# Value projection between the quads of a state-space convolution, tokens ordered by channel, coefficients shared with GpSimd

## The chip, the cores and the metric

One core of a Trainium2 chip runs the whole program in one launch. The metric is the device time of an execution in microseconds (us). Engines are named as the profile names them: PE is TensorE (PEld its weight loads), DVE is VectorE, ACT is ScalarE, POOL is GpSimd and SP is SyncE, which here only issues DMAs.

## The reference, cut to what matters

The input x has 32 sequences (B) of 32 tokens (S) and 512 features (E). The first half of the computation is a state-space convolution over the features of each token, then grouped attention within each sequence. In the convolution the 32 tokens of a sequence are the channels, each with a kernel of its own of length 512.

```
A = -exp(log_A_real) + 1j*A_imag;  dtA = A * dt            # dt = exp(log_dt), 64 modes per channel
Ct = Cc * (exp(dtA) - 1) / A
K = 2 * einsum('hn,hnl->hl', Ct, exp(dtA * arange(L))).real   # 32 kernels of 512
y = causal_conv(u, K) + u * D;  y = y * (l < length)
qkv = y @ w_qkv.T                                          # 32 heads of 128, 8 key and value heads
x = x + softmax(causal(q k / sqrt(128))) v @ w_dense.T
x = x + lora_ffn(cached_attention(x))                      # the second half, untouched here
```

## The kernel before, in words

All large products are done in three passes on values split into a high and a low part (`three_pass`, with `_hi` and `_lo` tiles of type fp32r): hi x hi, hi x lo, lo x hi. ACT makes a high part by a copy, DVE the low part by a subtraction.

`ssm_conv` works on the 32 channels. DVE computes exponentials, angles (`angles(g)`, four groups of eight channels) and the coefficients `alpha` and `beta`; ACT computes magnitudes and sines; `finish(g)` on DVE multiplies them, and `kernels(g)` on PE makes eight kernels of 512 from them (`p_kern`). ACT evicts these, POOL adds the skip term, and SP stores them to `kpad` in HBM. From there SP loads for each channel a Toeplitz matrix, 128 x 512 with rows shifted by one element (`toep`, seven buffers, 256 KB each). `convolve(s)` multiplies it with the channel's reversed input `u_rev`, four matmuls in fp32 of 128 columns each, where zero chunks stand before the input. Per quad (four channels) DVE masks the outputs (`mask_outputs`), ACT and DVE split them into `y_hi` and `y_lo`. Tokens stand there as (sequence, channel).

`gqa` is a second block; between two blocks all engines meet. It first makes the values of all heads: 16 tiles `p_proj` of 128 tokens x 512 columns, 12 matmuls each, stationary y and moving weights, two PSUM buffers; ACT evicts them to `v_out`, SP stores them to `v_attn`. Then eight heads follow (`body`, one loop per engine): ten tiles of query and key, each 12 matmuls with stationary weights and moving y (512 columns, half of the sequences), scores, the softmax on DVE and ACT, values, and eight tiles of the output product of the head before. SP loads the next head's weights meanwhile.

What sets the order is the code itself: each engine runs its instructions as written and waits on semaphores. All DMAs named here are on SP's one queue, issued in order; an instruction that waits there holds all behind it. The second half (`cached_qkv`, `cached_attention`, `output_ffn`) follows in further blocks. One place in it matters below: the output product of the cached attention reads its moving operand as 16 sequences of 32 tokens out of rows of 128.

```
w_hi[:, slot, g, to], w_lo[:, slot, g, to],
o_hi[:, bs, gs], o_lo[:, bs, gs], g == 0, g == G - 1)      # bs: 16 sequences, gs: 32 of 128
```

Of the kernel before, what the change touches and what calls it, by code (L numbers as in the profile page):

```python
# [15 lines left out]
F32 = mybir.dt.float32  # L16
# [107 lines left out]
def accurate_exp(step, v, x, r, k, ki):  # L124

    step(v.tensor_scalar(x, x, -87.0, 88.0, ALU.max, ALU.min))
# [7 lines left out]
    step(v.tensor_scalar(ki, k, 127.0, None, ALU.add))  # L134
    step(v.tensor_scalar(ki, ki, 23, None, ALU.logical_shift_left))
# [11 lines left out]

HG = 8
GROUPS = S // HG
NA = ANG - 2  # L150
TOEP = 7
KERNELS_AFTER = {2: 5, 3: 11}


def ssm_conv(nc, io, cst, x_res, y_hi, y_lo, weights, space):

    with ExitStack() as ctx:
# [18 lines left out]
        u_rev = sb("u_rev", [P, 2 * EC - 1, S, B])  # L176
# [5 lines left out]
        y = space[:, 0:NPP, :, :].rearrange("p n h s -> p (n h s)").rearrange("p (c b s) -> p c b s", c=EC, b=B)  # L182
# [7 lines left out]
        zeros_out = sem("zeros_out")  # L190
        decay_ready = sem("decay_ready")
# [3 lines left out]
        ratio_ready = sem("ratio_ready")  # L195
        u_in = sem("u_in")
        u_cleared = sem("u_cleared")
# [17 lines left out]
        v_weights_lo = sem("v_weights_lo")  # L215
        hi_ready = sem("hi_ready")
        d_re, d_im = tmp[:, 4, :], tmp[:, 5, :]
        lstep = cst[:, C_LSTEP:C_LSTEP + NA]
        group = lambda a, g: a[:, g * HG:(g + 1) * HG]
        flat = lambda a: a.rearrange("p h n -> p (h n)")  # L220
        y_flat = y[:, :, :, :].rearrange("p c b s -> p c (b s)")

        v_pieces = lambda q: [((2 * q + i) // EC, (2 * q + i) % EC) for i in range(2)]
        four_heads = lambda a, q: a.rearrange("p c (b s) -> p (c b) s", s=S)[:, :, 4 * q:4 * q + 4]
# [6 lines left out]
        def _(sp):  # L231
# [4 lines left out]
            sp.dma_start(u_rev[:, EC - 1:, :, :].rearrange("p c s b -> p c (s b)"),  # L236
# [3 lines left out]
            sp.dma_start(x_res[:, :, :], io["xT"].rearrange("(c p) n -> p c n", p=P)).then_inc(x_in, 16)  # L240

            w_qkv = io["w_qkv_t"].rearrange("(c p) n -> p c n", p=P)
            for n in range(2):
                at = (HQ + HK) * D + n * E
                sp.dma_start(weights.raw[:, n, :, 0:E], w_qkv[:, :, at:at + E]).then_inc(v_weights_in, 16)

            sp.wait_ge(zeros_out, 16)

            def load(s_at, slot):

                win = kpad[bass.ds(s_at * (P + E) + 1, P + E - 1)]
                win = bass.AP(tensor=win.tensor, offset=win.offset, ap=[[1, P], [1, E]])
                sp.dma_start(toep[:, slot, :], win).then_inc(toep_in[slot], 16)

            for g in range(GROUPS):
                sp.wait_ge(kern_ready, g + 1)
                sp.dma_start(kp_rows[g * HG:(g + 1) * HG, P:P + E].rearrange("h (i j) -> i h j", i=I_STEPS),
                             group(kern, g)).then_inc(kern_out, 16)
                sp.wait_ge(kern_out, 16 * g + 16)
                for s in range(g * HG, (g + 1) * HG):  # L260
                    if s >= TOEP:
                        sp.wait_ge(conv_done, s - TOEP + 1)
                    load(s, s % TOEP)
# [3 lines left out]
        def _(pool):  # L267
            step = Chain(pool, pool_step)
            tt = nc.gpsimd.tensor_tensor
            n_re, n_im, norm, t0, t1 = (ratio[:, i, :] for i in range(5))  # L270
            a_re, aim, c_re, c_im = tmp[:, 6, :], modes[:, 2, :], modes[:, 3, :], modes[:, 4, :]
            nc.gpsimd.memset(u_rev[:, 0:EC - 1, :, :], 0.0).then_inc(u_cleared, 1)
            pool.wait_ge(modes_in, 16)
            pool.wait_ge(decay_ready, 1)
            step(tt(t0, a_re, a_re, ALU.mult))
            step(tt(t1, aim, aim, ALU.mult))
            step(tt(norm, t0, t1, ALU.add))
            pool.engine_nop().then_inc(norm_ready, 1)
            step(tt(t0, c_re, a_re, ALU.mult))
            step(tt(t1, c_im, aim, ALU.mult))  # L280
            step(tt(n_re, t0, t1, ALU.add))
            step(tt(t0, c_im, a_re, ALU.mult))
            step(tt(t1, c_re, aim, ALU.mult))
            tt(n_im, t0, t1, ALU.subtract).then_inc(ratio_ready, 1)
            pool.wait_ge(row_in, 32)
            for g in range(GROUPS):
# [4 lines left out]
        def _(act):  # L291
            act.wait_ge(cst_in, 16)
            act.wait_ge(decay_ready, 1)
            for h in range(S):
                ins = nc.scalar.activation(mag[:, h, :], lstep, ACT.Exp, scale=d_re[:, h:h + 1])
                if h % HG == HG - 1:
                    ins.then_inc(mag_ready, 1)
            act.wait_ge(step_angles_ready, 1)
            nc.scalar.activation(step_ang[:, :, :], step_ang[:, :, :], ACT.Sin).then_inc(step_sines_ready, 1)
# [6 lines left out]
            for g in range(GROUPS):  # L306
                act.wait_ge(angles_ready, g + 1)
                nc.scalar.activation(group(ang, g), group(ang, g), ACT.Sin).then_inc(sines_ready, 1)
                take_kernel(g)
            act.wait_ge(v_weights_in, 32)  # L310
            for q in range(S // 4):
                act.wait_ge(y_ready, q + 1)
                nc.scalar.activation(four_heads(y_hi[:, :, :], q), four_heads(y_flat, q), ACT.Copy).then_inc(hi_ready, 1)
                if q < EC:
                    for n, c in v_pieces(q):
                        nc.scalar.activation(weights.hi[:, n, c, 0:E], weights.raw[:, n, c, 0:E], ACT.Copy).then_inc(v_weights_hi, 1)

        @block.vector
        def _(v):
# [3 lines left out]
            step(v.tensor_copy(expo[:, 0:2, :], modes[:, 0:2, :]))  # L323
            accurate_exp(step, v, expo[:, 0:2, :], tmp[:, 0:2, :], tmp[:, 2:4, :], tmpi[:, 0:2, :])
            dt, ea, aim = expo[:, 0, :], expo[:, 1, :], modes[:, 2, :]
            a_re = tmp[:, 6, :]
            step(v.tensor_scalar(a_re, ea, -1.0, None, ALU.mult))
            step(v.tensor_tensor(d_re, a_re, dt, ALU.mult))
            v.tensor_tensor(d_im, aim, dt, ALU.mult).then_inc(decay_ready, 1)
            v.wait_ge(decay_ready, 1)  # L330
            v.wait_ge(cst_in, 16)
            for f in range(2):
                step(v.tensor_copy(step_ang[:, f, :], d_im))
# [1566 lines left out]
```

## Time and profile before

| | |
|---|---|
| median of 3 runs | 1679.85 us (1676.03 to 1679.92) |
| profiled execution | 1675.69 us, its span 1673.5 us |
| granted clock of PE | 0.993 in the mean |
| busy share of the span | PE 96%, PEld 84%, DVE 66%, ACT 56%, POOL 21% |
| DMA | 290.69 MB, 174 GB/s in the mean |

The span goes from the first to the last instruction; the execution's own time has 2.2 us more around it. A busy share is a mean over all stages: the first stage is as different from it as can be, since there PE starts late and waits for the other engines. "Idle before" gives the time for which an engine waited ahead of a row, and what ended it.

### The profile page before, as it was taken

To read this page: it belongs to the slowest core of one execution; us is meant where nothing else is said; L and a number is where in the kernel's file an instruction comes from. 1 tells how busy PE (TensorE), PEld (TensorE's weight loads), DVE (VectorE), ACT (ScalarE), POOL (GpSimd) and SP (SyncE) were. 2 spreads that over 40 slices of the span, in tenths; PEclk is the share of its full clock that TensorE was granted. 3 is DMA by queue.
4 is the path that set the end of the run, shared out by engine and by line. 5 is a ranking of instruction groups with operands and counts; after the bars stand their busy time and mean duration, and the time that the engine had idled before them with its cause. 6 is when DMAs were issued, how large, how long until landed. Compare 5 with 4: busy or idle time off the path is not lost.

```text
span 1673.5 us, 34167 instructions
## 1 busy us (share of the span) xinstructions
PE 1613.3 (96%) x10792; PEld 1404.3 (84%) x10792; DVE 1105.6 (66%) x2938; ACT 944.6 (56%) x2396; POOL 355.3 (21%) x370
## 2 busy tenths in 40 slices
PE   2899999999999999999989999999999999899998
PEld 2787888888888788888869999999999999877777
DVE  8405543454446657777768988989898898744443
ACT  3224323232322257667668999999999999712221
POOL 1000000000000146556532222223223222112210
PEclk9999999999999999999979999999999999999999
DMA  6621122201210333434568989998998998574301
GB/s 231 212 89 51 67 70 69 69 25 44 69 63 26 145 115 113 133 109 130 157 227 286 308 293 312 310 307 293 316 311 288 316 312 296 189 271 151 121 5 51
DMA packets 239311, 290.69 MB, mean 174 GB/s; under 512 B 18682, under 2 KB 182938, under 8 KB 239258
## 3 DMA queue, kind: packets, MB, share of 16 engines
q1 hardware_dynamic: 220826, 222.89, 40.4%
q0 software_dynamic: 18432, 67.12, 12.1%
q8 instruction: 30, 0.49, 0.1%
q14 instruction: 23, 0.19, 0.0%
HBM read 237.43 MB, written 50.41 MB: 172 GB/s over the span
## 4 chain that ended last, share of the span: by engine, by line
PE 63%; SPq 1%; DMA 1%; issue 0%; ACT 0%; DVE 0%; POOLq 0%; POOL 0%
PE p_val L1564 14%; PE p_turn L1543 7%; PE p_tile L452 5%; PE p_tile L450 5%; PE p_tile L451 5%; PE p_out L450 4%; PE p_out L452 4%; PE p_out L451 4%; PE p_score L450 4%; PE p_score L451 3%; PE p_score L452 3%; PE p_turn L1174 2%; PE p_score L1524 2%; PE p_val L1571 1%; PE p_val L1549 1%; SPq L879 1%
## 5 line engine op out<-in xcount | busy, mean ns | idle before, releaser
L1564 PE MATMUL p_val<-probs_t,vals 128*128 128x128 f32 x2048 | 274.5, 277 | 1.0 <-DMA vals<-in_v_pages,rows_now 1.0
L1564 PEld LDWEIGHTS p_val<-probs_t,vals 128*128 128x128 f32 x2048 | 249.5, 192 | 3.7 <-DMA vals<-in_v_pages,rows_now 1.4
L1480 DVE CUSTOM_DVE_ANT_0 probs<-p_score,mask 128x544 f32<-128x544 f32 x256 | 184.4, 720 | 50.7 <-issue 44.3
L1384 ACT ACTIVATE probs<-probs,low 128x544 f32<-128x544 f32 x256 | 190.4, 744 | 0.3 <-DVE low L1480 0.3
L1060 POOL TENSOR_TENSOR w_lo<-w_raw,w_hi 128x512 fp32r<-128x512 f32 x44 | 57.6, 1315 | 547.3 <-DVE w_hi L1098 530.8
L1469 DVE TENSOR_TENSOR wo_lo<-keys,wo_hi 128x544 fp32r<-128x544 f32 x224 | 162.4, 725 | 1.4 <-ACT wo_hi L1379 0.7
L450 PE MATMUL p_tile<-w_hi,y_hi 128*128 128x512 f32 x384 | 156.9, 409 | 2.4 <-PEq L463 2.4
L1392 ACT ACTIVATE probs_t<-p_turn 128x512 f32<-128x512 f32 x256 | 149.2, 583 | 17.3 <-PE p_turn L1543 17.2
L1379 ACT ACTIVATE wo_hi<-keys 128x544 fp32r<-128x544 f32 x224 | 145.6, 650 | 18.6 <-PE p_score L452 17.5
L1543 PE MATMUL p_turn<-cst,probs 128*128 128x128 f32 x1024 | 154.5, 274 | 0.7 <-ACT probs_t L1392 0.7
L450 PE MATMUL p_score<-wo_hi,q_hi 128*128 128x288 f32 x448 | 150.3, 336 | 0.8 <-DVE wo_lo L1469 0.4
L452 PE MATMUL p_tile<-w_hi,y_lo 128*128 128x512 f32 x384 | 150.9, 393 | 0.0
L451 PE MATMUL p_tile<-w_lo,y_hi 128*128 128x512 f32 x384 | 150.0, 391 | 0.0
L1331 POOL DMA_INDIRECT vals<-in_v_pages,rows_now x128 | 129.2, 1009 | 39.1 <-issue 31.2
L1489 DVE TENSOR_SCALAR probs<-probs,inverse 128x544 f32<-128x544 f32 x256 | 129.0, 504 | 9.1
L452 PE MATMUL p_score<-wo_hi,q_lo 128*128 128x288 f32 x448 | 130.3, 291 | 0.0
L451 PE MATMUL p_score<-wo_lo,q_hi 128*128 128x288 f32 x448 | 130.2, 291 | 0.0
L1039 ACT ACTIVATE squared<-p_tile 128x128 f32<-128x128 f32 x320 | 84.1, 277 | 78.2 <-PE p_tile L452 78.1
L450 PE MATMUL p_proj<-y_hi,w_hi 128*128 128x512 f32 x320 | 126.4, 395 | 0.2 <-DVE w_lo L689 0.2
L451 PE MATMUL p_proj<-y_lo,w_hi 128*128 128x512 f32 x320 | 124.7, 390 | 0.0
L1070 POOL TENSOR_TENSOR part_a<-part_a,part_b 128x512 f32<-128x512 f32 x80 | 103.4, 1292 | 99.8 <-DVE part_b L1140 97.4
L452 PE MATMUL p_proj<-y_hi,w_lo 128*128 128x512 f32 x320 | 124.5, 389 | 0.0
(210 smaller groups left out, 3595.2 us busy)
## 6 DMA issues: line engine op xcount, KB each, us to landing
keys<-in_k_pages SPq DMA_DIRECT2D x512, 128.0 KB, 5.1
qk_new<-x_res SPq DMA_DIRECT2D x80, 256.0 KB, 2.3
x_res<-qk_new SPq DMA_DIRECT2D x32, 512.0 KB, 6.9
o_new<-x_res SPq DMA_DIRECT2D x32, 512.0 KB, 5.4
w_raw<-in_w_vkq_t SPq DMA_DIRECT2D x12, 1024.0 KB, 5.7
w_raw<-in_w_qkv_t SPq DMA_DIRECT2D x10, 1024.0 KB, 7.9
toep<-kpad SPq DMA_DIRECT2D x32, 256.0 KB, 4.3
w_raw<-in_w_dense_t SPq DMA_DIRECT2D x8, 1024.0 KB, 5.3
```

The source lines that it names most:

```text
L450: pe.matmul(out, a_hi, b_hi, start=start, stop=False)
L451: pe.matmul(out, a_hi, b_lo, start=False, stop=False)
L452: return pe.matmul(out, a_lo, b_hi, start=False, stop=stop)
L1331: pool.indirect_dma_start(to, None, source, bass.IndirectOffsetOnAxis(ap=rows, axis=0)).then_inc(done, 16)
L1379: nc.scalar.activation(k_hi[:, i % 2, :].rearrange("p (n s) -> p n s", s=S), keys[slot][:, :, k, :], ACT.Copy).then_inc(k_hi_ready, 1)
L1384: nc.scalar.activation(probs[:, i % 8, :], probs[:, i % 8, :], ACT.Exp, bias=low[:, i % 4:i % 4 + 1], scale=-1.0, accum_out=total[:, i % 4 ...
L1392: nc.scalar.activation(probs_t[:, i % 2, :, :], p_turn[:, :, :], ACT.Copy).then_inc(turned_taken, 1)
L1469: v.tensor_tensor(k_lo[:, i % 2, :].rearrange("p (n s) -> p n s", s=S), keys[slot][:, :, k, :], k_hi[:, i % 2, :].rearrange("p (n s) -> p ...
L1480: v.tensor_tensor_reduce(out=probs[:, i % 8, :], in0=score_at(i % 2, slice(0, KEYS)), in1=mask[:, i // HK, :], scale=1.0, scalar=3e38, op0 ...
L1489: v.tensor_scalar(probs[:, i % 8, :], probs[:, i % 8, :], inverse[:, i % 4:i % 4 + 1], None, ALU.mult).then_inc(probs_ready, 1)
L1543: mm = pe.transpose(p_turn[:, n, :], probs[:, i % 8, n * P:(n + 1) * P], ident)
L1564: mm = pe.matmul(p_val[:, h, half * P:(half + 1) * P], vals[:, slot, c, k * D:(k + 1) * D], probs_t[:, i % 2, c, :], start=(c == 0 and hal ...
```

## The change

Values are no longer made in a pass of their own. The PSUM tiles `p_proj`, the tile `v_out` and their semaphores move to a class `Projection` that both blocks share, and PE makes the two value tiles of a quad right behind the next quad's convolution. For this the tokens of y are ordered as (channel, sequence): a quad is then 128 tokens in one run. Queries and keys are still made by halves of the sequences, so `half_columns` picks 32 runs of 16 columns as moving operand, and the eviction puts the columns back in the order of sequences (`by_token`). The values' rows in `v_attn` have the new order too, and a head's values are loaded by four DMAs of 32 partitions instead of one.

In the opening, POOL computes part of the coefficients and the exponential of the decay (`pool_exp`, 23 steps), which DVE did; `u_rev` has no zero chunks any more, and the four matmuls of a channel have 128, 96, 64 and 32 columns; the masks are made by POOL. ACT computes the magnitudes in three parts and splits the value weights earlier. On SP's queue the load of `x_res` (2 MB) moves behind the seventh Toeplitz load, the key weights into the opening, the query and output weights of head 0 ahead of load 15, and the stores of values between the loads. The last value tile's eviction and the second half of the query weights' split stay in `gqa`.

```diff
+    def keep_values(self, nc, act, i):
+
+        act.wait_ge(self.done, i + 1)
+        if i >= 2:
+            act.wait_ge(self.v_stored[i % 2], 16 * (i // 2))
+        nc.scalar.activation(self.v_out[:, i % 2, :], self.out[:, i % 2, :], ACT.Copy).then_inc(self.taken, 1)
...
+    def store_values(self, sp, i, v_attn):
+
+        t, n = i // 2, i % 2
+        sp.wait_ge(self.taken, i + 1)
+        sp.dma_start(v_attn[t * P:(t + 1) * P, n * E:(n + 1) * E], self.v_out[:, n, :]).then_inc(self.v_stored[n], 16)
...
+def by_token(p):
+
+    return p.rearrange("p (s b) -> p b s", s=S)
+
+
+def half_columns(y, c, hf):
+
+    return y[:, c, :].rearrange("p (s b) -> p s b", b=B)[:, :, hf * B // 2:(hf + 1) * B // 2]
...
+def pool_exp(step, p, x, src, r, k, ki):
...
+        step(p.tensor_scalar(r, k, -part, None, ALU.mult))
+        step(p.tensor_tensor(x, r, x, ALU.add))
+    step(p.tensor_scalar(r, x, EXP_TERMS[0], None, ALU.mult))
+    for term in EXP_TERMS[1:]:
+        step(p.tensor_scalar(r, r, term, None, ALU.add))
+        step(p.tensor_tensor(r, r, x, ALU.mult))
+    step(p.tensor_scalar(r, r, 1.0, None, ALU.add))
+    step(p.tensor_scalar(ki, k, 127.0, 2.0 ** 23, ALU.add, ALU.mult))
+    step(p.tensor_tensor(x, r, ki.bitcast(F32), ALU.mult))
...
-            sp.dma_start(x_res[:, :, :], io["xT"].rearrange("(c p) n -> p c n", p=P)).then_inc(x_in, 16)
...
+                    if s == TOEP:
+                        sp.dma_start(x_res[:, :, :], io["xT"].rearrange("(c p) n -> p c n", p=P)).then_inc(x_in, 16)
+                    if s == 2 * TOEP + 1:
+                        sp.wait_ge(v_weights_lo, EC)
+                        sp.dma_start(weights.raw[:, 0, :, 0:E], w_qkv[:, :, 0:E]).then_inc(project.w_in, 16)
+                        sp.wait_ge(v_weights_lo, 2 * EC)
+                        sp.dma_start(weights.raw[:, 1, :, 0:E],
+                                     io["w_dense_t"].rearrange("(m p) n -> p m n", p=P)[:, 0:G, :]).then_inc(project.wd_in, 16)
+                    if s >= 2 * TOEP + 1 and s % 4 == 3:
+                        store_quad((s - 2 * TOEP - 1) // 4)
+                    load(s)
+            for q in range(QUADS - 3, QUADS - 1):
+                store_quad(q)
+            project.store_values(sp, VT - 2, io["v_attn"])
...
+            pool_exp(step, nc.gpsimd, expo[:, 2, :], d_re[:, :], tmp[:, 4, :], tmp[:, 5, :], tmpi[:, 2, :])
+            pool.engine_nop().then_inc(growth_ready, 1)
...
+            magnitudes(2 * HG, 3 * HG)
+            take_kernel(0)
+            magnitudes(3 * HG, S)
...
+            for g in range(2, GROUPS):
+                sines(g)
+                split_high(g)
+                keep_values(2 * g - 2)
+                keep_values(2 * g - 1)
...
+                split_high(q)
+                keep_values(2 * q - 2)
+                keep_values(2 * q - 1)
+            act.wait_ge(project.w_in, 32)
+            act.wait_ge(project.done, VT - 1)
+            for c in range(EC):
+                hi = nc.scalar.activation(weights.hi[:, 0, c, 0:E], weights.raw[:, 0, c, 0:E], ACT.Copy)
+                hi.then_inc(q_hi_ready, 1) if c < LATE else hi.then_inc(project.w_hi_ready, 1) if c == EC - 1 else None
+                if c == LATE:
+                    keep_values(VT - 2)
...
             v.wait_ge(norm_ready, 1)
             step(v.reciprocal(inv, ratio[:, 2, :]))
+            angles(0)
...
+            v.wait_ge(growth_ready, 1)
...
+            split_low(1)
+            for g in range(2, GROUPS):
+                angles(g)
+                mask_outputs(g)
+                finish(g)
+                split_low(g)
...
+            def convolve(q):
+                if q >= 2:
+                    pe.wait_ge(y_ready, q - 1)
+                for i in range(4):
+                    s = 4 * q + i
+                    pe.wait_ge(toep_in[s % TOEP], 16 * (s // TOEP + 1))
+                    for d in range(EC):
+                        last = pe.matmul(p_conv[:, q % 2, i, d:EC, :], toep[:, s % TOEP, d * P:(d + 1) * P],
+                                         u_rev[:, 0:EC - d, s, :], start=(d == 0 and i == 0), stop=(d == EC - 1),
+                                         skip_group_check=True)
+                    last.then_inc(conv_done, 1)
+
+            def values(q):
+                pe.wait_ge(split_done, q + 1)
+                for n in range(2):
+                    if q >= 1:
+                        pe.wait_ge(project.taken, 2 * q + n - 1)
+                    for c in range(EC):
+                        if q == 0:
+                            pe.wait_ge(v_weights_lo, n * EC + c + 1)
+                        last = three_pass(pe, project.out[:, n, :], four(y_hi, q)[:, c], four(y_lo, q)[:, c],
+                                          weights.hi[:, n, c, 0:E], weights.lo[:, n, c, 0:E], c == 0, c == EC - 1)
+                    last.then_inc(project.done, 1)
 
             kernels(0)
+            pe.wait_ge(u_in, 16)
+            convolve(0)
             kernels(1)
-            pe.wait_ge(u_in, 16)
-            pe.wait_ge(u_cleared, 1)
-            for g in range(GROUPS):
-                for s in range(g * HG, (g + 1) * HG):
-                    convolve(s)
-                    if s == KERNELS_AFTER.get(g + 2):
-                        kernels(g + 2)
+            convolve(1)
+            values(0)
+            for q in range(2, QUADS):
+                convolve(q)
+                values(q - 1)
+                if q < GROUPS:
+                    kernels(q)
+            pe.wait_ge(k_lo_ready, 1)
+            values(QUADS - 1)
...
-                sp.dma_start(v_nat[:, :, :], v_rows[:, :, bass.ds(v_col, D)]).then_inc(v_in, 16)
+                for j in range(4):
+                    sp.dma_start(v_nat[S * j:S * j + S, :, :], v_rows[j, :, :, bass.ds(v_col, D)]).then_inc(v_in, 16)
...
-                    nc.scalar.activation(to, p_proj[:, i % 2, :].rearrange("p (b s) -> p b s", s=S), ACT.Copy).then_inc(proj_taken, 1)
+                    nc.scalar.activation(to, by_token(p_proj[:, i % 2, :]), ACT.Copy).then_inc(proj_taken, 1)
...
-            for t in range(VT):
-                if t >= 2:
-                    pe.wait_ge(proj_taken, t - 1)
...
-                    at = slice(hf * HALF, (hf + 1) * HALF)
...
-                                             y_hi[:, c, at], y_lo[:, c, at], c == 0, c == EC - 1)
+                                             half_columns(y_hi, c, hf), half_columns(y_lo, c, hf), c == 0, c == EC - 1)
```

Where instructions moved, the built programs show it. On PE, before, at the end of the convolution and behind the blocks' meeting (`p_conv` is the convolution, `p_proj` a value tile; in brackets what an instruction waits for):

```order
L432 MATMUL p_conv<-u_rev,toep 128x128 [waits toep_in2]
L432 MATMUL p_conv<-u_rev,toep 128x128 x3
L432 MATMUL p_conv<-u_rev,toep 128x128 [waits toep_in3]
L432 MATMUL p_conv<-u_rev,toep 128x128 x3
L157 UNCONDITIONAL_BRANCH
L746 UNCONDITIONAL_BRANCH [waits barrier_Pool_Activation_PE_DVE_SP_release]
L450 MATMUL p_proj<-w_hi,y_hi 128x512
L451 MATMUL p_proj<-w_lo,y_hi 128x512
L452 MATMUL p_proj<-w_hi,y_lo 128x512
```

And on PE with the change, behind the second quad's last channels:

```order
L572 MATMUL p_conv<-u_rev,toep 128x128 [waits toep_in6]
L572 MATMUL p_conv<-u_rev,toep 128x96
L572 MATMUL p_conv<-u_rev,toep 128x64
L572 MATMUL p_conv<-u_rev,toep 128x32
L572 MATMUL p_conv<-u_rev,toep 128x128 [waits toep_in0]
L572 MATMUL p_conv<-u_rev,toep 128x96
L572 MATMUL p_conv<-u_rev,toep 128x64
L572 MATMUL p_conv<-u_rev,toep 128x32
L606 MATMUL p_proj<-w_hi,y_hi 128x512 [waits v_weights_lo,split_done]
L607 MATMUL p_proj<-w_lo,y_hi 128x512
L608 MATMUL p_proj<-w_hi,y_lo 128x512
```

The first value tile follows the eighth channel directly, and a channel's later matmuls are narrower. On SP, before, from the opening to the values' stores (`w_raw` are weights, `kpad` the kernels in HBM):

```order
L239 DMA kpad<-zeros 32x128
L240 DMA x_res<-in_xT 128x4x1024
L245 DMA w_raw<-in_w_qkv_t 128x4x512 x2
L257 DMA kpad<-kern 16x8x32
L253 DMA toep<-kpad 128x512 x8
L257 DMA kpad<-kern 16x8x32
L253 DMA toep<-kpad 128x512 x8
```

And with the change:

```order
L300 DMA kpad<-zeros 32x128
L305 DMA w_raw<-in_w_qkv_t 128x4x512 x2
L306 DMA w_raw<-in_w_qkv_t 128x4x128
L325 DMA kpad<-kern 16x8x32
L317 DMA toep<-kpad 128x512 x7
L330 DMA x_res<-in_xT 128x4x1024
L317 DMA toep<-kpad 128x512
L325 DMA kpad<-kern 16x8x32
L317 DMA toep<-kpad 128x512 x7
L333 DMA w_raw<-in_w_qkv_t 128x4x512
L335 DMA w_raw<-in_w_dense_t 128x4x512
L173 DMA v_attn<-v_out 128x512 x2
```

`x_res` now stands ahead of the eighth load and the second group's store. On DVE, before, behind the angles of group 0 (from the decay's copy to `expo` to the coefficients):

```order
L121 TENSOR_SCALAR ang<-ang 128x512
L342 ISA
L345 COPY expo<-tmp 128x32
L126 TENSOR_SCALAR expo<-expo 128x32
L127 TENSOR_SCALAR tmp<-expo 128x32
L128 TENSOR_SCALAR tmp<-tmp 128x32
```

And with the change, at the same place:

```order
L121 TENSOR_SCALAR ang<-ang 128x512
L478 ISA
L485 TENSOR_TENSOR ratio<-ratio,tmp 128x32
L486 TENSOR_TENSOR ratio<-ratio,tmp 128x32
L492 TENSOR_TENSOR tmp<-expo,step_ang 128x32
L493 TENSOR_TENSOR tmp<-expo,step_ang 128x32
```

The exponential is gone from there; the row L492 waits for POOL's.

## Rows read from the trace of the kernel before

**Rows 1.** Busy time of each engine by stretch: length, engines, PE clock, DMA share, GB/s

```profile
0.00:32.90 32.90, 2.01 (x33) 1.76 (x33) 27.31 (x91) 12.09 (x38) 6.11 (x15) 1.00 0.70 242
32.90:70.90 38.00, 32.42 (x290) 31.38 (x289) 27.70 (x45) 11.35 (x21) 0.70 (x3) 1.00 0.60 196
70.90:115.10 44.20, 43.98 (x193) 36.09 (x194) 3.12 (x5) 11.09 (x16) 0.00 (x0) 1.00 0.41 143
233.00:287.00 54.00, 54.00 (x346) 43.75 (x345) 25.77 (x40) 15.40 (x26) 0.00 (x0) 1.00 0.16 54
```

**Rows 2.** Timeline of PE, 20 to 71 us: start, length, operation, count, idle before

```profile
24.48 1.03 PE L423 MATMUL p_kern<-ang,coef 128*16 128x32 f32 x16 [24.48 <-DVE coef L383]
...
32.89 6.81 PE L432 MATMUL p_conv<-u_rev,toep 128*128 128x128 f32 x48
...
60.75 7.38 PE L432 MATMUL p_conv<-u_rev,toep 128*128 128x128 f32 x64 [1.65 <-DMA toep<-kpad]
```

**Rows 3.** Timeline of DVE, the opening and the end of the convolution

```profile
2.64 0.79 DVE L323 COPY expo<-modes 128x64 f32<-128x64 f32 x1 [1.66 <-DMA modes<-in_modes]
...
10.03 0.78 DVE L339 TENSOR_TENSOR ang<-tmp,cst 128x512 f32<-128x512 f32 x1
...
14.68 0.18 DVE L345 COPY expo<-tmp 128x32 f32<-128x32 f32 x1
...
22.75 0.69 DVE L380 TENSOR_TENSOR ang<-ang,mag 128x512 f32<-128x512 f32 x1
...
68.17 1.02 DVE L387 TENSOR_TENSOR keys<-p_conv,keep 128x512 f32<-128x512 f32 x1 [1.99 <-PE p_conv L432]
...
69.89 0.69 DVE L393 TENSOR_TENSOR y_lo<-keys,y_hi 128x512 fp32r<-128x512 f32 x1 [0.18 <-ACT y_hi L313]
```

**Rows 4.** Timeline of POOL, the last of its coefficient products

```profile
10.02 0.25 POOL L282 TENSOR_TENSOR ratio<-modes,tmp 128x32 f32<-128x32 f32 x1
10.35 0.58 POOL L283 TENSOR_TENSOR ratio<-modes 128x32 f32<-128x32 f32 x1
11.00 0.65 POOL L284 TENSOR_TENSOR ratio<-ratio 128x32 f32<-128x32 f32 x1
```

**Rows 5.** Timeline of SP's queue, 28 to 30 us: the first Toeplitz loads' issues

```profile
27.91 2.24 SPq L253 DMA_DIRECT2D toep<-kpad  x5
```

**Rows 6.** DMA view, 0 to 70 us: GB/s in 40 slices, then issues with us to landing

```profile
GB/s 0 161 229 225 407 415 420 427 415 406 408 370 46 2 0 9 64 304 288 378 98 75 111 291 329 366 114 6 165 349 303 361 44 102 339 332 384 41 0 0
...
toep<-kpad SPq DMA_DIRECT2D x32, 256.0 KB, 4.3
...
cst<-in_cst SPq DMA_DIRECT2D x1, 454.0 KB, 3.9
```

**Rows 7.** Timeline of PE: first value matmul, first matmul of head 0

```profile
70.90 0.47 PE L450 MATMUL p_proj<-w_hi,y_hi 128*128 128x512 f32 x1 [2.77 <-PEq L157]
...
115.06 0.39 PE L450 MATMUL p_proj<-y_hi,w_hi 128*128 128x512 f32 x1
```

**Rows 8.** Timeline of ACT: a split of y, an eviction of values

```profile
69.22 0.63 ACT L313 ACTIVATE y_hi<-keys 128x512 fp32r<-128x512 f32 x1 [2.90 <-DVE keys L387]
...
112.54 0.60 ACT L583 ACTIVATE v_out<-p_proj 128x512 f32<-128x512 f32 x1 [2.12 <-PE p_proj L452]
```

**Rows 9.** Timeline of PE: output product of the cached attention, then feed-forward

```profile
1599.80 0.40 PE L450 MATMUL p_out<-o_hi,wo_hi 128*128 128x512 f32 x1
...
1601.22 0.40 PE L450 MATMUL p_out<-o_hi,wo_hi 128*128 128x512 f32 x1
...
1661.74 0.39 PE L452 MATMUL p_out<-o_hi,wo_lo 128*128 128x512 f32 x1
...
1663.10 0.39 PE L452 MATMUL p_out<-o_hi,wo_lo 128*128 128x512 f32 x1
```

**Rows 10.** PE's groups by form: fp32 matmuls of 128 columns, count, busy us, mean ns

```profile
L1564 PE MATMUL p_val<-probs_t,vals 128*128 128x128 f32 x2048 | 274.5, 277 | 1.0 <-DMA vals<-in_v_pages,rows_now 1.0
...
L432 PE MATMUL p_conv<-u_rev,toep 128*128 128x128 f32 x256 | 31.4, 284 | 2.8 <-DMA toep<-kpad 2.8
```

More of the change, by code:

```diff
@@ L157, in ssm_conv @@
+def ssm_conv(nc, io, cst, x_res, y_hi, y_lo, weights, project, space):
     with ExitStack() as ctx:
@@ L268, in _ @@
             step = Chain(pool, pool_step)
[L269 to L272, printed above, removed]
+            tt, ts = nc.gpsimd.tensor_tensor, nc.gpsimd.tensor_scalar
+            ea, aim, c_re, c_im = expo[:, 1, :], modes[:, 2, :], modes[:, 3, :], modes[:, 4, :]
@@ L273, in _ @@
+            re_row, im_row = cst[:, C_RE:C_RE + 1], cst[:, C_IM:C_IM + 1]
+            a1, a2, norm, g1, g2, t0, t1, aa, f1, f2 = (ratio[:, i, :] for i in range(10))
             pool.wait_ge(modes_in, 16)
-            pool.wait_ge(decay_ready, 1)
[L275 to L280, printed above, removed]
@@ L291, in _, with magnitudes, table, sines @@
         def _(act):
[L292 to L299, printed above, removed]
+            def magnitudes(first, last):
+                for h in range(first, last):
+                    ins = nc.scalar.activation(mag[:, h, :], lstep, ACT.Exp, scale=d_re[:, h:h + 1])
+                    if h % HG == HG - 1:
+                        ins.then_inc(mag_ready, 1)
+            def table(func):
+                nc.scalar.activation(idle[:, :], zeros[:, 0:1], func)
+            def sines(g):
+                act.wait_ge(angles_ready, g + 1)
+                nc.scalar.activation(group(ang, g), group(ang, g), ACT.Sin).then_inc(sines_ready, 1)
             def take_kernel(g):
@@ new lines, in _ @@
+            sines(0)
+            magnitudes(2 * HG, 3 * HG)
+            take_kernel(0)
+            magnitudes(3 * HG, S)
+            table(ACT.Sin)
+            act.wait_ge(v_weights_in, 32)
+            split_v(0)
+            sines(1)
+            for i in range(1, EC + 1):
+                split_v(i)
+            take_kernel(1)
+            split_high(0)
+            for i in range(EC + 1, 2 * EC):
+                split_v(i)
+            split_high(1)
+            act.wait_ge(project.w_in, 16)
@@ L396, in _ @@
             finish(0)
             angles(1)
-            v.wait_ge(row_in, 32)
-            step(v.tensor_copy(len_f[:, :], len_i[:, :]))
-            for c in range(EC):
-                step(v.tensor_scalar(keep[:, c, :], len_f[:, :], cst[:, C_LPOS + c:C_LPOS + c + 1], None, ALU.is_gt))
+            split_v(0)
             finish(1)
-            angles(2)
-            finish(2)
+            for i in range(1, EC):
+                split_v(i)
+            v.wait_ge(keep_ready, 1)
             mask_outputs(0)
-            angles(3)
@@ L730, in _ @@
             v.memset(top[:, :, :], 0.0).then_inc(out_added, 2)
[L731 removed]
+            for c in range(LATE, EC):
                 split_w(0, c)
```

268 lines of the change are left out of this document (142 added, 126 removed).

## The prediction

> **What bounds the kernel now.** I read the table by stretches first, to find which engine sets each stage. TensorE (PE) is busy all of 54.0 us in a steady head of the first attention, and nearly all of the value projection (43.98 of 44.20 us); in the first 32.9 us it does only 2.01 us of work, and in the convolution stretch it idles 5.6 of 38.0 us [rows 1]. So from about 71 us on every TensorE microsecond counts, and ahead of it the time is set by chains between engines. These chains I read from the timelines. The first kernel matmul starts at 24.48 and the first convolution at 32.89; the last convolution records run 60.75 to 68.1 [rows 2]. VectorE (DVE) is the chain up to 24.48: a copy at 2.64 and an exponential, the angles of group 0 from 10.03, a second exponential from 14.68, coefficient products, and from 22.75 the four rows that the first kernel waits for [rows 3]. The value projection then runs from 70.90 and the first head from 115.06 [rows 7]. The change can win only ahead of 115.06, by filling TensorE's holes with value tiles. After it, it can only lose, because there TensorE never waits.
>
> **First kernel, 24.5 to about 24.0.** On VectorE a copy of 0.79 us at 2.64 goes, and three short rows of about 0.2, so what stands at 10.03 would start near 8.6; with the reciprocal moved ahead of it (some 0.4, after POOL's norm at 8.8) it is 9.3. The angles of group 0 take 4.6 us (10.03 to 14.68), so to 13.9. Then VectorE waits, since the second exponential, from 14.68, has gone to GpSimd (POOL) [rows 3]. POOL does 11 products first and then four more and the 23 steps of its exponential. Its rows for this size start 0.33 us apart alone (10.02 to 10.35), and 0.65 plus a step of 0.07 when VectorE streams 512 columns (10.35 to 11.65, beside the first angle rows) [rows 4]. Constants land 3.9 us after their issue, the queue's second, at about 1.2 [rows 6], so 11 x 0.33 from 5.1 gives 8.8. Until 13.9 it goes at 0.7, which is 7 steps; the other 20 at 0.33 take 6.6, to 20.5. Behind VectorE's wait stand its eight coefficient products (0.18 like the 14.68 row, about 0.22 with the step, 1.8 us) and the four rows of `finish` (22.75 to the kernel at 24.48, 1.7 us) [rows 2, 3]: 24.0. POOL's tensor-scalar form does not occur in this trace. By 0.33 throughout the start is 21.2; at 0.48, halfway to the contended pace, for the last 20 it is 27.0. I take 24.0, as VectorE is idle then and nothing contends.
>
> **The Toeplitz loads.** From the first kernel to the first load's issue it stays 3.43 us (24.48 to 27.91), to its landing another 4.3: 31.7, and seven loads are issued at 0.45 [rows 5, 6]. What moves is the 2 MB of x_res. It was in the opening burst; now it stands on SP's queue ahead of load 7, and the second group's kernel store, then the loads of group 1, stand behind it. Seven loads issued from 27.4 are in by 34.5; 2 MB at the 410 GB/s of the opening's slices takes 5.1 us, and load 7 (256 KB at some 330 GB/s, 0.8 us) lands at 40.3 [rows 6]. TensorE has six or seven channels done by 37 and waits there some 3 us. That is the last large hole: channel 7 ends at 41.0.
>
> **TensorE from 41.0.** A value tile is 12 matmuls 0.227 us apart, 2.72 us (twelve starts of 0.227, as the whole-run rows of [rows 9] have it); eight quads have 16 of them, 43.6 us, unchanged in number and now unbroken. A convolution channel is 8 records of 0.115 us, 0.92 us (64 in 7.38) [rows 2]. Its four matmuls shrink from 4x128 moving columns to 128+96+64+32, 320 of 512. By columns that is 0.58 us; if the weight load sets the pace it stays 0.92. No row has full weights with few columns, so I take the middle, 0.75, and 24 channels remain: 18.0 us. Two groups of kernels add 1.2. In all 41.0 + 43.6 + 18.0 + 1.2 = 103.8.
>
> Beside this lies everything else of the stage. ScalarE (ACT) has per quad one split (0.63) and two evictions (0.60) [rows 8], VectorE one masking and one split (1.02 and 0.69 at 68.17 and 69.89), and twice more a group's angles and finish (6.3 us) [rows 3]; a quad of TensorE is 8.4 us. Group 2's kernels come at 55.5 and pass store and first load (7.7 us) by 63.2; the quad that uses them starts at 64.5. The 2 MB of query and output weights that SP now issues ahead of load 15, at about 43, are in with that load by 55.5, needed at 57.7. SP's new waits for evictions hold the loads queued behind them, but a load is due one pair of tiles later (5.4 us) and takes 4.3 [rows 6]. If this cover goes, each of the last four quads waits; that is a rival below. The Q weights' split is in the last tile's shadow: four splits and an eviction at 0.57 to 0.60, 2.9 us against 2.72, so 0.3 us stick out, and the block's end costs another 0.32 (70.58 to 70.90 now) [rows 3, 7]. The first head begins at 104.5 instead of 115.06: **10.6 us won**. From the bounds (21.2 with 0.58 us a channel; 27.0 with 0.92) it is 4 to 15.5.
>
> **The heads pay.** Tokens by channel means that a half of the sequences is no longer one run of 512 columns: `half_columns` reads 32 runs of 16 elements. These are the moving operands of all query and key tiles, 8 heads x 10 tiles x 12 = 960 matmuls, in the stage where TensorE has no idle time [rows 1]. The trace has one place with the same precision and a broken moving operand. The output projection of the cached attention reads `o_hi[:, bs, gs]`, 16 runs of 32. Six of its matmuls take 1.42 us (1599.80 to 1601.22), 0.2367 each; the feed-forward on the same PSUM tile reads whole runs and takes 1.36 (1661.74 to 1663.10), 0.2267 each [rows 9]. Both have nothing before them to wait for. So 16 runs cost 10.0 ns, 0.62 per run, and 32 runs 20 ns: 960 x 0.020 = **19.2 us lost**. If the price is per instruction it is 9.6 us. I take the price per run: each break costs the reader a little, and the convolution's fp32 matmuls, with four runs, last 284 ns in the mean with their slow start, against 277 for whole runs of the same size [rows 10]; a fixed 10 ns is hardly there.
>
> The Trainium skill, "Advanced Engine Details and Errata", section SBUF Cachelines, says that accesses within a 16-byte line run at full rate, and that a penalty falls on a new line for each access. Sixteen fp32 elements fill four such lines, so by it the heads would lose nothing and the kernel would end at 1669; the trace disagrees already at runs of 128 bytes (0.2367 against 0.2267), so I weight it as the rival "free" below.
>
> The evictions of these tiles read PSUM with a step of 16 elements. The nearest row is 0.60 for whole runs [rows 8]; doubled to 1.2, a tile of 2.9 us still covers it, as there are two buffers: 0, with at most some 0.5 us once, in head 0, where the scores follow the last eviction directly. Value loads become four DMAs per head, three more issues of about 0.45 on SP [rows 5]; the tables and weights behind them have most of a 54 us head, so 0.
>
> **Sum.** 19.2 - 10.6 = +8.6 us. The profiled execution lies at 1675.69 (its span 1673.5), the median of the runs at 1679.85; the difference is added to the median: 1688.5. About 0.3%, 5.0 us, is what a measurement of this kernel can tell from no change.
>
> **Rivals.**
> (a) Price per instruction: heads lose 9.6, the front wins 10.6: -1.0, 1679. For it: one pattern alone is priced by rows. Against: the fp32 rows above. Chance 0.16.
> (b) Free, faster than before: the excess of rows 9 belongs to the 512-byte step between those runs and not to their number; here the step is 128 bytes. Then only the gain is left, -10.6, 1669 (4 to 15.5 us gained: 1664 to 1676). It decides below about 6 ns per matmul. Chance 0.17.
> (c) Loads late: SP's queue, with stores that wait for evictions ahead of loads, brings each of the last four or five quads some 2 us late. That takes back 8 to 10 us, leaving +17 to +19, 1698. Against: a margin of 1 to 3 us by the sums above. Chance 0.09.
> That the tiles do not move between quads is excluded by the order of the built program.
>
> **How the numbers follow.** The forecast has 0.58, with its own range 1683 to 1695 from the bounds of the gain; in it 0.49 lies beyond +5.0 and 0.09 within. Rival (a) gives 0.13 to "same" and 0.03 to faster, (b) 0.17 to faster, (c) 0.09 to slower. Together: faster 0.20, same 0.22, slower 0.58. The range goes from 1668, inside rival (b), to 1696, short of (c); about 0.16 is left out.
>
> **What would show it.** In the profile of the changed kernel: first `p_kern` near 24.0; one hole in TensorE around 37 to 40 that a `toep` load or its queue ends, and value tiles without gaps after it; first query tile near 104.5; a start-to-start of about 0.247 us in the query tiles (0.237 for (a), 0.227 for (b)), and a head of some 56.4 us in place of 54. The stages after the first attention should be as they were. The prediction is wrong if the query tiles keep 0.227, or if the front gains under 4 us.

## The result: slower by 0.7%

The changed kernel takes 1689.68 us in the median (8 runs, 1687.7 to 1690.68), the kernel before 1678.12 (8 runs): a ratio of 1.0068 (95% interval 1.0057 to 1.0079), 11.6 us more. The profiled execution took 1688.01, its span 1686.2, so 12.7 more than the span before. By stretches, as in [rows 1] (length, then busy time of PE, PEld, DVE, ACT, POOL, PE clock, DMA share, GB/s):

```profile
0.00:30.60 30.60, 1.04 (x16) 0.88 (x16) 19.12 (x56) 16.59 (x45) 14.43 (x48) 1.00 0.56 186
30.60:52.50 21.90, 21.85 (x104) 20.37 (x105) 11.88 (x21) 5.38 (x11) 0.20 (x1) 1.00 0.86 273
52.50:113.90 61.40, 61.33 (x393) 53.70 (x391) 17.31 (x31) 15.99 (x28) 0.54 (x2) 1.00 0.48 159
240.00:295.70 55.70, 55.69 (x346) 43.90 (x345) 25.83 (x41) 15.55 (x25) 0.00 (x0) 1.00 0.18 52
```

The edit did what it says: from 30.65 to the blocks' meeting PE has no hole. Yet the same work ends only 0.7 us earlier, and a head is 1.6 us longer. The timeline of PE, which answers to [rows 2, 7], shows the first half of that:

```profile
23.79 1.04 PE L561 MATMUL p_kern<-ang,coef 128*16 128x32 f32 x16 [23.79 <-DVE coef L508]
30.65 7.00 PE L572 MATMUL p_conv<-u_rev,toep 128*128 128x128 f32 x32 [5.83 <-DMA toep<-kpad]
...
38.55 7.04 PE L572 MATMUL p_conv<-u_rev,toep 128*128 128x128 f32 x32
45.40 0.77 PE L606 MATMUL p_proj<-w_hi,y_hi 128*128 128x512 f32 x1
...
47.26 0.63 PE L607 MATMUL p_proj<-w_lo,y_hi 128*128 128x512 f32 x1
47.68 0.63 PE L608 MATMUL p_proj<-w_hi,y_lo 128*128 128x512 f32 x1
...
50.01 0.39 PE L607 MATMUL p_proj<-w_lo,y_hi 128*128 128x512 f32 x1
50.24 0.39 PE L608 MATMUL p_proj<-w_hi,y_lo 128*128 128x512 f32 x1
...
52.51 3.66 PE L572 MATMUL p_conv<-u_rev,toep 128*128 128x128 f32 x32
56.01 0.48 PE L606 MATMUL p_proj<-w_hi,y_hi 128*128 128x512 f32 x1
...
114.36 0.47 PE L606 MATMUL p_proj<-y_hi,w_hi 128*128 128x512 f32 x1 [0.53 <-PEq L213]
```

A quad (32 records, shown in one row though their columns differ) takes 6.9 us twice, and then 3.5 (52.51 to 56.01). Value matmuls start 0.43 us apart up to 48.5, and 0.227 from 50 on: 512 columns in 0.427 us is TensorE's lower level, 1.2 GHz. Before, the first dozen of the convolution's records started 0.21 us apart and the next ones 0.112 (48 in 6.81 us [rows 2]). The head's first query tile starts at 114.36, where it was 115.06 [rows 7].

The second half is the head's length, from the starts of the first scores in two heads, 55.68 us apart (54.08 before); an eviction of a query tile (ACT) is as short as those in [rows 8]:

```profile
223.16 1.08 PE L915 MATMUL p_score<-q_t,k_t 128*32 128x128 f32 x32
...
278.84 1.08 PE L915 MATMUL p_score<-q_t,k_t 128*32 128x128 f32 x32
```

```profile
117.51 0.60 ACT L752 ACTIVATE q_t<-p_proj 128x512 f32<-128x512 f32 x1 [2.67 <-PE p_proj L608]
```

The opening's chain, against [rows 3, 4], on DVE and POOL, and SP's loads with the landing of x_res, against [rows 5, 6]:

```profile
13.90 0.19 DVE L486 TENSOR_TENSOR ratio<-ratio,tmp 128x32 f32<-128x32 f32 x1
20.25 0.19 DVE L492 TENSOR_TENSOR tmp<-expo,step_ang 128x32 f32<-128x32 f32 x1 [6.17 <-POOLq L372]
```

```profile
14.20 0.25 POOL L201 TENSOR_TENSOR expo<-tmp,expo 128x32 f32<-128x32 f32 x1
14.54 0.29 POOL L202 TENSOR_SCALAR tmp<-expo 128x32 f32<-128x32 f32 x1
...
19.85 0.25 POOL L208 TENSOR_TENSOR expo<-tmp,tmpi 128x32 f32<-128x32 f32 x1
```

```profile
27.22 3.20 SPq L317 DMA_DIRECT2D toep<-kpad  x7
30.47 0.44 SPq L330 DMA_DIRECT2D x_res<-in_xT  x1
32.57 0.32 SPq L317 DMA_DIRECT2D toep<-kpad  x1
```

```profile
x_res<-in_xT SPq DMA_DIRECT2D x1, 2048.0 KB, 10.7
```

### The profile page after: what moved, and what is told of

Read it like the earlier page. It is cut to its first block, busy times and chain, and to the rows that moved or that the text cites. A ratio compares the mean times of both kernels' runs of the same rounds, so it can differ in the third digit from the quotient of the medians.

```text
span 1686.2 us, 34240 instructions
## 1 busy us (share of the span) xinstructions
PE 1631.7 (97%) x10792; PEld 1410.6 (84%) x10792; DVE 1097.2 (65%) x2907; ACT 948.1 (56%) x2404; POOL 363.4 (22%) x403
## 4 chain that ended last, share of the span: by engine, by line
PE 63%; SPq 1%; DMA 1%; issue 0%; ACT 0%; DVE 0%; POOLq 0%; POOL 0%
PE p_val L1695 13%; PE p_turn L1674 7%; PE p_tile L608 5%; PE p_tile L606 5%; PE p_tile L607 5%; PE p_out L606 4%; PE p_out L608 4%; PE p_out L607 4%; PE p_score L606 4%; PE p_score L607 3%; PE p_score L608 3%; PE p_turn L1305 2%; PE p_score L1655 2%; PE p_val L1702 1%; PE p_val L1680 1%; SPq L1010 1%
## 5 line engine op out<-in xcount | busy, mean ns | idle before, releaser
L1523 ACT ACTIVATE probs_t<-p_turn 128x512 f32<-128x512 f32 x256 | 149.2, 583 | 17.5 <-PE p_turn L1674 17.4
L606 PE MATMUL p_proj<-y_hi,w_hi 128*128 128x512 f32 x320 | 130.6, 408 | 1.1 <-PEq L213 0.5
L608 PE MATMUL p_proj<-y_hi,w_lo 128*128 128x512 f32 x320 | 129.0, 403 | 0.0
L607 PE MATMUL p_proj<-y_lo,w_hi 128*128 128x512 f32 x320 | 129.0, 403 | 0.0
```

The source lines that it names most:

```text
L606: pe.matmul(out, a_hi, b_hi, start=start, stop=False)
L607: pe.matmul(out, a_hi, b_lo, start=False, stop=False)
L608: return pe.matmul(out, a_lo, b_hi, start=False, stop=stop)
L1523: nc.scalar.activation(probs_t[:, i % 2, :, :], p_turn[:, :, :], ACT.Copy).then_inc(turned_taken, 1)
```

## The experiments

**The heads: one run of columns instead of 32.**

```diff
-    return y[:, c, :].rearrange("p (s b) -> p s b", b=B)[:, :, hf * B // 2:(hf + 1) * B // 2]
+    return y[:, c, hf * HALF:(hf + 1) * HALF]
```

> Changed kernel; only the moving operand of the query and key tiles of the first attention is read as one run of 512 columns (the wrong tokens, so the output differs from the reference) instead of 32 runs of 16. Theory A (the broken operand is the whole loss of the heads): start-to-start of these matmuls 0.227 us instead of 0.240, a head 54.1 us instead of 55.7, time 1677, that is 960 x 0.0133 = 12.7 us less than the changed kernel. Rival (the strided eviction, the four value DMAs or the scores cost it): pitch 0.227 but a head stays above 55 us, time 1683 or more.

Measured: 1676.37 us, 13.3 under the changed kernel; a head takes 54.10 (the scores of heads 3 and 4 start so):

```profile
273.41 0.86 PE L915 MATMUL p_score<-q_t,k_t 128*32 128x128 f32 x24
...
327.51 1.08 PE L915 MATMUL p_score<-q_t,k_t 128*32 128x128 f32 x32
```

Evictions, value DMAs and scores were left as changed, so they add nothing to a head that can be told (54.08 before).

**The same operand in the kernel before.**

```diff
-                                             y_hi[:, c, at], y_lo[:, c, at], c == 0, c == EC - 1)
+                                             *(a[:, c, :].rearrange("p (s b) -> p s b", b=B)[:, :, hf * B // 2:(hf + 1) * B // 2]
+                                               for a in (y_hi, y_lo)), c == 0, c == EC - 1)
```

> The kernel before; only the query and key tiles of the first attention read their moving operand as 32 runs of 16 columns (wrong tokens, so the output differs). Theory A: start-to-start 0.240, a head 55.7 us in place of 54.08, time 12.7 us above the kernel before: 1690.5 to 1691. Rival (the price comes from the changed kernel's other parts, its strided eviction among them): under 5 us above.

Measured: 1690.86, 13.4 above the kernel before beside it (1677.48); heads of 55.63:

```profile
224.63 1.08 PE L783 MATMUL p_score<-q_t,k_t 128*32 128x128 f32 x32
...
280.26 1.08 PE L783 MATMUL p_score<-q_t,k_t 128*32 128x128 f32 x32
```

Taken away there and put in here, the broken operand is worth the same: theory A holds.

**What a broken operand costs.**

```diff
+    runs, pitch = [(1, 512), (8, 128), (16, 64), (64, 16), (128, 8)][head]
+    span = y[:, c, 0:runs * pitch] if runs * pitch < TOK else y[:, c, :]
+    return span.rearrange("p (r k) -> p r k", k=pitch)[:, :, 0:HALF // runs] if runs > 1 else y[:, c, hf * HALF:(hf + 1) * HALF]
```

> Changed kernel; each of the five query and key tiles of a half reads its moving operand in another way: 1 run of 512, 8 runs of 64, 16 runs of 32, 64 runs of 8, 128 runs of 4 columns (runs at even distance over 1024 columns; wrong tokens, so the output differs). Only the start-to-start times count. Known so far: 1 run 0.2267, 16 runs 0.2367, 32 runs 0.240. The prediction's price per run (0.62 ns) gives 0.232, 0.237, 0.266, 0.306. A price per instruction gives 0.237 to 0.240 for every broken form. A price that grows with the logarithm of the runs (3 ns per doubling from 16 to 32) gives 0.234, 0.237, 0.243, 0.247.

This kernel and the next ran once each, for these distances alone. First matmul of a tile, for 8, 16, 64 and 128 runs, and of the tile of one run behind them (12 matmuls a tile; timeline of PE, head 2):

```profile
206.88 0.39 PE L608 MATMUL p_proj<-y_hi,w_hi 128*128 128x512 f32 x1
...
209.60 0.40 PE L608 MATMUL p_proj<-y_hi,w_hi 128*128 128x512 f32 x1
...
212.45 0.39 PE L608 MATMUL p_proj<-y_hi,w_hi 128*128 128x512 f32 x1
...
215.25 0.40 PE L608 MATMUL p_proj<-y_hi,w_hi 128*128 128x512 f32 x1
...
218.04 0.39 PE L608 MATMUL p_proj<-y_hi,w_hi 128*128 128x512 f32 x1
```

A twelfth of each difference: 0.227, 0.2375, 0.233, 0.2325. None of the three laws fits: eight runs are free, and 64 or 128 cost less than 16.

**Other distances between the runs.** Only the list is another: `[(32, 32), (32, 24), (16, 48), (32, 17), (256, 4)]`.

> As e2_run_lengths, with other forms: 32 runs of 16 columns that start every 32 columns (as in the changed kernel), 32 runs of 16 every 24, 16 runs of 32 every 48, 32 runs of 16 every 17, 256 runs of 2 every 4. e2_run_lengths gave 0.227 for 8 runs, 0.2375 for 16, 0.2325 for 64 and 0.233 for 128, with 0.240 for 32 here, so neither a price per run nor one per instruction holds. Theory S (the distance between the runs, 128 or 256 bytes, sets the price): 32 runs every 24 or 17 columns and 16 runs every 48 cost less than 0.235, and 0.240 stays with the first form alone. Rival (the length of a run sets it, 16 and 32 columns being the worst): 0.240, 0.240, 0.2375, 0.240, and 256 runs at 0.233 or less.

The same rows here, from the second tile on, and behind the fifth the first form again:

```profile
218.03 0.39 PE L608 MATMUL p_proj<-y_hi,w_hi 128*128 128x512 f32 x1
...
220.82 0.39 PE L608 MATMUL p_proj<-y_hi,w_hi 128*128 128x512 f32 x1
...
223.58 0.41 PE L608 MATMUL p_proj<-y_hi,w_hi 128*128 128x512 f32 x1
...
226.50 0.64 PE L608 MATMUL p_proj<-y_hi,w_hi 128*128 128x512 f32 x1
...
231.93 0.42 PE L608 MATMUL p_proj<-y_hi,w_hi 128*128 128x512 f32 x1
```

32 runs every 24 columns: 0.2325; 16 every 48: 0.230; 32 every 17: 0.243; 256 runs of 2: 0.4525. With the same number and length of runs the distance moves the price between 6 and 16 ns, so the rival falls. Theory S holds for 24 and 48 and fails for 17. What sets it beyond that stays open.

**Full columns in the convolution.**

```diff
-                        last = pe.matmul(p_conv[:, q % 2, i, d:EC, :], toep[:, s % TOEP, d * P:(d + 1) * P],
-                                         u_rev[:, 0:EC - d, s, :], start=(d == 0 and i == 0), stop=(d == EC - 1),
+                        last = pe.matmul(p_conv[:, q % 2, i, :, :], toep[:, s % TOEP, d * P:(d + 1) * P],
+                                         u_rev[:, 0:EC, s, :], start=(d == 0 and i == 0), stop=(d == EC - 1),
```

> Changed kernel; the four convolution matmuls of a channel have 128 moving columns each again instead of 128, 96, 64 and 32 (all four chunks of the input are read, so sums hold terms that do not belong there and the output differs). Theory R (the narrow matmuls keep TensorE at its lower rate): the first convolution goes to 0.115 us per record after some 12 records as before the change, the first value tile starts near 43 us instead of 45.4 with a pitch of 0.227 from its start, head 0 starts near 110.5, time 1685 to 1686. Rival (the rate is held down by something else, such as the longer idle time before): first two quads at 0.21 per record as now, or longer, and 1690 or more. Both theories: later quads stay at 3.66 us per quad, since there the weight load and not the columns sets the pace; if columns set it, they grow by 0.17 to 0.34 us a channel.

Measured: 1685.39, 4.3 under the changed kernel:

```profile
30.68 6.03 PE L572 MATMUL p_conv<-u_rev,toep 128*128 128x128 f32 x32 [5.74 <-DMA toep<-kpad]
...
37.21 2.94 PE L572 MATMUL p_conv<-u_rev,toep 128*128 128x128 f32 x24
41.96 1.16 PE L572 MATMUL p_conv<-u_rev,toep 128*128 128x128 f32 x8 [1.80 <-DMA toep<-kpad]
42.88 0.48 PE L606 MATMUL p_proj<-w_hi,y_hi 128*128 128x512 f32 x1
...
48.44 3.74 PE L572 MATMUL p_conv<-u_rev,toep 128*128 128x128 f32 x32
51.93 0.48 PE L606 MATMUL p_proj<-w_hi,y_hi 128*128 128x512 f32 x1
```

With 60% more columns PE is done sooner. The first quad turns fast on its way (after 22 of its 32 records, at 35.3 us, where the expectation had 12), the second is fast, and now the wait for load 7 appears. A later quad takes 3.49 us (48.44 to the next values at 51.93), as with narrow matmuls: columns cost nothing there, and the quad's 32 weight loads (PEld) start 0.112 us apart in both kernels. Head 0 starts at 110.32. Theory R holds; e1, e2, e6 and e9, which keep the narrow matmuls, also take 6.8 us or more for each of the first two quads.

**Work ahead of the convolution.**

```diff
+            pe.wait_ge(cst_in, 16)
+            for i in range(8):
+                pe.matmul(project.out[:, 1, 0:256], cst[:, C_ID:C_ID + P], cst[:, C_ID:C_ID + 256], start=True, stop=True)
```

> Changed kernel; eight extra matmuls of 256 columns (constants by constants, into a PSUM tile that is overwritten later) stand on TensorE between the first kernels and the first convolution, where it waits 5.8 us for a Toeplitz load. Theory R: TensorE is at its higher rate when the first convolution begins; quad 0 takes 3.7 us instead of 6.9, then it waits for loads until some 41.9; values begin near 43 and head 0 near 110.5, time 1685 to 1686. If narrow matmuls bring the lower rate back, quad 1 is slow again and the gain is under 2 us. Rival (the rate has nothing to do with the work ahead): unchanged, 1689.7, or later if the extra work delays the first convolution beyond 30.65.

Measured: 1689.06, which its four runs (1688.53 to 1690.87) do not tell from the changed kernel:

```profile
31.08 3.73 PE L572 MATMUL p_conv<-u_rev,toep 128*128 128x128 f32 x32 [0.95 <-DMA toep<-kpad]
...
42.87 1.92 PE L572 MATMUL p_conv<-u_rev,toep 128*128 128x128 f32 x8 [4.69 <-DMA toep<-kpad]
44.60 0.77 PE L609 MATMUL p_proj<-w_hi,y_hi 128*128 128x512 f32 x1
```

The first quad is fast, as theory R says, but the time was not won: PE waits 4.7 us for load 7, and comes out of the wait at the lower level. Here the PE clock column (behind POOL) shows it:

```profile
41.60:48.20 6.60, 5.33 (x17) 4.56 (x18) 2.16 (x4) 1.15 (x2) 0.00 (x0) 0.50 0.64 164
```

**x_res behind the Toeplitz loads**, with the extra matmuls and without them.

```diff
-                    if s == TOEP:
-                        sp.dma_start(x_res[:, :, :], io["xT"].rearrange("(c p) n -> p c n", p=P)).then_inc(x_in, 16)
+            sp.dma_start(x_res[:, :, :], io["xT"].rearrange("(c p) n -> p c n", p=P)).then_inc(x_in, 16)
             for q in range(QUADS - 3, QUADS - 1):
```

> e4_warm, with the load of x_res moved behind the last Toeplitz load (nothing needs x_res before head 1). In e4_warm TensorE was fast from the first convolution on but then waited 4.7 us, to 42.9, for load 7, which stands behind x_res on the queue, and made its first value tile at the lower rate again. Theory (that 2 MB ahead of load 7 was the next limit, hidden in the changed kernel by the slow matmuls): no wait there, values begin near 39 to 40 at 0.227, head 0 starts near 108.5, time 1684. Rival (load 7 is late for another reason, its slot or the DMA engines' other traffic): values at 42.9 or later and 1688 to 1689.

> Changed kernel with the one edit that the load of x_res stands behind the last Toeplitz load, without the extra matmuls. Theory (in the changed kernel the 2 MB ahead of load 7 cost nothing, because the first two quads at TensorE's lower rate last until load 7 is in): first value tile at 45.4 and slow until some 48.5 as now, head 0 at 114, time 1689 to 1690, the same as the changed kernel; so the 8 us of e5_warm_xlate need both edits. Rival (the load order is worth several us by itself): head 0 before 112 and 1687 or less.

Measured: 1681.08 with them, values from 38.97 and head 0 from 106.39; 1688.15 without (1687.99 to 1689.39), values from 45.64:

```profile
35.38 3.76 PE L571 MATMUL p_conv<-u_rev,toep 128*128 128x128 f32 x32
38.97 0.47 PE L608 MATMUL p_proj<-w_hi,y_hi 128*128 128x512 f32 x1
```

The edits alone give 0.6 and 1.5 us, no more than single runs of these kernels differ, both together 8.6 us. The two causes hide each other: the slow matmuls cover the late load, and the late load takes what fast matmuls win.

**A version with whole runs in both stages.** y is ordered as (half of the sequences, channel, sequence); a value tile is eight channels of sixteen sequences.

```diff
-        y = space[:, 0:NPP, :, :].rearrange("p n h s -> p (n h s)").rearrange("p (c s b) -> p c s b", c=EC, b=B)
+        y = space[:, 0:NPP, :, :].rearrange("p n h s -> p (n h s)").rearrange("p (c h s b) -> p (c h) s b", c=EC, h=2, s=S)
...
-        sp.dma_start(v_attn[t * P:(t + 1) * P, n * E:(n + 1) * E], self.v_out[:, n, :]).then_inc(self.v_stored[n], 16)
+        rows = v_attn.rearrange("(o s h b) n -> o h s b n", o=4, s=8, h=2)[t // 2, t % 2]
+        sp.dma_start(rows[:, :, n * E:(n + 1) * E], self.v_out[:, n, :]).then_inc(self.v_stored[n], 16)
...
-                pe.wait_ge(split_done, q + 1)
+                pe.wait_ge(split_done, q // 2 * 2 + 2)
```

> A version meant to keep both: y is ordered as (half of the sequences, channel, sequence), so that a half is one run of 512 columns and a value tile is eight channels by sixteen sequences, also one run; value tiles follow two quads behind the convolution instead of one, stores go to rows in (channel, sequence) order, x_res loads behind the last Toeplitz load, eight extra matmuls keep TensorE at its rate ahead of the first convolution, and the second group's kernels stand inside the first quad. Heads as before the change (54.08 us, 0.227). If the front loses its holes, TensorE has from 30.7: 32 x 0.915 + 43.6 + 1.2 + some 2 of waits = 106.8 and head 0 starts near 107.5, 7.5 us ahead of before: 1670 to 1671. Rival (the third quad, which now comes before any value tile, waits for the second group's loads by 4 us or more and the rate falls again): head 0 at 112 or later, 1675 or more.

> e8_octets, where TensorE waited 2.3 us for load 8 ahead of the third quad and then ran at its lower rate to some 50 us. Two edits: four extra matmuls of 256 columns fill that wait, and the second group's kernels stand behind the first channel instead of the second, so its loads start some 0.9 us sooner. Theory R (rate): third quad at 3.7 us instead of 5.8, value tiles at 0.227 from their start, head 0 some 4 us earlier: 1670. Rival (the wait simply grows, or the rate falls all the same): 1673 to 1674.

Measured: 1673.97 (ratio to before 0.9976, 0.9966 to 0.9985), and filled 1673.22 (0.9974, 0.9963 to 0.9985). Heads take 54.08. The third quad and what follows, first without and then with the filling:

```profile
41.30 5.79 PE L572 MATMUL p_conv<-u_rev,toep 128*128 128x128 f32 x32 [2.31 <-DMA toep<-kpad]
46.90 0.78 PE L610 MATMUL p_proj<-w_hi,y_hi 128*128 128x512 f32 x1
...
113.33 0.47 PE L610 MATMUL p_proj<-y_hi,w_hi 128*128 128x512 f32 x1 [1.09 <-PEq L214]
```

```profile
40.25 3.65 PE L572 MATMUL p_conv<-u_rev,toep 128*128 128x128 f32 x32
43.74 0.47 PE L612 MATMUL p_proj<-w_hi,y_hi 128*128 128x512 f32 x1
...
108.47 0.47 PE L612 MATMUL p_proj<-y_hi,w_hi 128*128 128x512 f32 x1 [1.09 <-PEq L214]
```

Unfilled, the third quad waits 2.3 us, falls to the lower level on its way (PE clock 0.50 from 42.9 to 49.6), and head 0 is late, as the rival had it, though with a shorter wait than its 4 us; the time lies between the two forecasts. Filled, quad and values are as theory R says, head 0 4.9 us sooner. The profiled executions lie 4.1 apart (spans 1674.0 and 1669.9), the medians only 0.75, and the second by itself is the rival's number. Single runs of these two kernels spread over 8 and 5 us, so the times do not settle what the filling is worth. Both are faster than the kernel before, by 3.5 and 4.5 us.

## Why the forecast was near, and where its steps missed

The sign and the likeliest case came out, 1689.68 us against 1688.5. That the number is so near is luck. The gain ahead of the heads was 0.7 us and not 10.6, the loss in them 13.0 and not 19.2, and the two errors partly cancel (by the traces, 13.0 less 0.7, and 0.4 behind the first attention, make the 12.7 between the spans). The difference of the medians is 11.6 against 8.6; the rest of the nearness is that the median of the kernel before is 1.7 us lower over eight runs than over the three that the forecast added to. By the prediction's own sign, a front that gains under 4 us, its account of the front is wrong. Its range for that gain is mis-added too: the bounds that it names give 3.5 and 17.5, not 4 to 15.5, and 0.7 lies below either.

1. First kernel, 24.0: it was 23.79. DVE waits 6.17 us for POOL's exponential, and the chain behind it is as forecast. Within POOL's part two small errors cancel: ten of its 27 steps start by 13.9, not seven, and alone they are 0.34 to 0.37 apart, not 0.33.
2. x_res ahead of load 7: the cause is right (e5), and 41.96 in e3, where channel 7 waits for it, is 1.7 later than the forecast 40.3. In the changed kernel no hole is seen, since PE was slower than the load.
3. "Channel 7 ends at 41.0" failed: values begin at 45.40 (4.4 us). I had PE at its higher level after some records, as before the change; with narrow matmuls it stayed at the lower one (e3), in value tiles too until 48.5 (7.11 us instead of 5.44 for two tiles: 1.7 more).
4. "I take the middle, 0.75" failed: six quads take 21.2 us from start to start, 0.88 a channel, 3.2 more than 18.0. The bound by the weight load was the right one; the narrowing gains nothing. The Trainium skill, "TensorE: Matmul & The Clock Gate", section LDWEIGHTS (loading the stationary operand), has the time of a weight load set by the weights' own columns, which the change left at 128; the equal quads of e3 (3.49 and 3.50) agree.
5. Changes between convolution, values and kernels cost some 0.1 us each in the later quads, 0.7 in all (0.31 from the first to the second value matmul at 56.01). 4.4 + 1.7 + 3.2 + 0.7 is 10.0, and head 0 starts 9.9 after the forecast: of 10.6 us won, 0.7 is left.
6. "Price per run", 20 ns, failed: a matmul takes 0.240, so 13 ns. From head 0 to the last head's scores the trace has 402.7 us against 389.7 before: 13.0 lost, not 19.2. Rival (a), price per instruction, lay closer in size at 9.6, but e2 and e6 show that it is no law either. By the Trainium skill, "Advanced Engine Details and Errata", section SBUF Cachelines, runs that fill 16-byte lines should cost nothing; 32 runs of 16 elements, four such lines each, cost 13 ns here, so the measurement decides against it. Runs of two elements, half a line, take twice as long as one whole run (0.4525). What sets the price between these is open.
7. Rival (b), a free operand, is refuted by e1 and e7, though e6 shows that the distance between runs, on which it rested, does move the price. Rival (c) is not seen: from 30.65 to 113.4 no Toeplitz load is waited for.

Not tried: POOL's exponential by itself.

## What to carry to other kernels

Before a layout is changed for one stage, price the broken operand in the stage that has no idle time, by one kernel that reads it so. A bound engine's hole may have two causes that hide each other: remove each alone and both together before calling one harmless. Fewer columns in a matmul won nothing where the weight loads set the pace (a quad took 3.5 us either way), and in the opening they lost 4.3 us.

## What was not expected of the hardware

- PE, busy without a pause from 30.65 to 45.40 with matmuls of 128, 96, 64 and 32 columns, stayed at 1.2 GHz to 48.5; with 128 columns in each matmul (e3) it rose during the first quad. The profile's PE clock column says 1.00 in both stretches, and 0.50 only in stretches behind a first rise (e4, e8); ahead of that, only the distance of the starts shows the level.
- The price of a broken moving operand of 512 columns is not in order of its runs: 0.227 for 8, 0.2375 for 16, 0.240 for 32, 0.233 for 64 and 128, each with gaps as long as the runs; and for 32 runs 0.2325, 0.240 or 0.243 by their distance.
